# A linear attention stage rewritten in eight equal steps per tile, with every second query unit exponentiated head by head

### Which function is being tuned?

```python
q = einsum('oc,bcn->bon', Wq, x)
kv = einsum('oc,bcn->bon', Wkv, context)
k, v = split(kv, 2, axis=1)
q = softmax(split_heads(q), axis=-2) * scale     # over the 64 of a head
k = softmax(split_heads(k), axis=-1)             # over the 512 positions
v = split_heads(v)
ctx = einsum('bhdn,bhen->bhde', k, v)
out = einsum('bhde,bhdn->bhen', ctx, q).reshape(b, h * e, n)
out = einsum('oc,bcn->bon', Wout, out) + b_out[None, :, None]
mean = mean(out, axis=1, keepdims=True)
var = var(out, axis=1, keepdims=True)
return (out - mean) * rsqrt(var + 1e-05) * g
```

### What was edited?

Every tile is now worked in a span of eight equal steps. In step j TensorE transposes unit j of the keys of tile t, makes the key logits j of tile t+1, transposes queries j of t, and makes query logits j of t+1; the product with the context, the mixes, the output and the transpose back of older tiles have fixed steps. Keys and queries have one PSUM bank each for their transposes (before two shared ones), and the ring of three banks now alternates between keys and queries. The context and the normed rows are rounded a tile earlier, into buffers of their own for each parity of the tile.

The output product is turned over: q is the stationary side and M, 64 columns, the moving one, so that positions come out on the partitions. The transpose of y and its bias pass on ScalarE are gone. The mean over the channels is taken out of the weights G and the bias once, at the start, and the bias is added by VectorE. The mixes contract over 128 rows (half of them zero) instead of 64, and the context product has 128 stationary columns instead of 64.

Of the query units the even ones go as before. For the odd ones VectorE takes only the negated maxima, and ScalarE takes eight exponentials of 64 columns straight from PSUM, each with its head's bias, and each with its sum into qsum.

```diff
-        cs, xs = (sb(x, [P, 2, D], F32R) for x in ("cs", "xs"))
-        wv, wo = sb("wv", [DH0, H0, S]), sb("wo", [DH0, H0, S])
-        G = sb("G", [S, H0, S])
-        bout, gain = sb("bout", [P, 1]), sb("gain", [P, 1])
+        cs, xs = (sb(x, [P, 2, 2, D], F32R) for x in ("cs", "xs"))
+        wv, wo = sb("wv", [DH0, H0, 2, S]), sb("wo", [DH0, H0, S])
+        G, gmean = sb("G", [P, H0, S]), sb("gmean", [P, H0])
+        brow, bmean, gain = sb("brow", [P, S]), sb("bmean", [P, 1]), sb("gain", [P, 1])
...
-        kc = sb("kc", [S, 2, HW])
+        kc = sb("kc", [P, 2, HW])
         M = sb("M", [P, UN, S])
-        y = sb("y", [P, D])
         dev, sq = (sb(x, [P, UN, S]) for x in ("dev", "sq"))
-        cmean, cvar, crstd = (sb(x, [P, UN]) for x in ("cmean", "cvar", "crstd"))
+        cvar, crstd = (sb(x, [P, UN]) for x in ("cvar", "crstd"))
         a_ps = [pb(f"a{i}") for i in range(3)]
-        t_ps = [pb(f"t{i}") for i in range(2)]
+        tk_ps, tq_ps = pb("tk"), pb("tq")
         kc_ps, mt_ps, out_ps = pb("kc"), pb("mt"), pb("out")
-        keys_ps, queries_ps = (lambda i: a_ps[i % 3]), (lambda i: a_ps[(UN + i) % 3])
+        keys_ps, queries_ps = (lambda j: a_ps[2 * j % 3]), (lambda j: a_ps[(2 * j + 1) % 3])
         block = ctx.enter_context(nc.Block())
 
-        LEAD = {"kexp": 1, "qsub": 3, "ktev": 2, "qdev": 2, "tk": 16, "tq": 16, "kcev": 1, "mtev": 1, "added": 1, "lg": 1}
+        LEAD = {"kexp": 1, "qsub": 1, "qexp": 1, "ktev": 1, "qdev": 1, "tk": 16, "kcev": 1, "mtev": 1, "dev": 1}
...
-        def steps(eng, A, Bpart, pair, loaded=False):
-
-            A(0, 0)
-            pair(0, 0)
+        by_head = lambda x: x.rearrange("p (h d) -> p h d", h=H0)
+
+        def spans(eng, step, loaded=False):
+
+            def span(t, u, ahead, new, mid, old, older):
+                for j in range(UN):
+                    step(t, u, j, ahead, new, mid, old, older)
+
+            span(-1, 1, True, True, False, False, False)
+            span(0, 0, True, True, True, False, False)
+            span(1, 1, True, True, True, True, False)
             for x in range(1, 4) if loaded else ():
                 eng.wait_ge(s[f"x{x}"], 16)
-            with eng.Fori(0, TILES // 2 - 1) as it:
+            with eng.Fori(0, TILES // 2 - 2) as it:
                 for u in range(2):
-                    pair(it * 2 + 1 + u, 1 - u)
-            Bpart(TILES - 1, 1)
+                    span(it * 2 + 2 + u, u, True, True, True, True, True)
+            span(LAST - 1, 0, False, True, True, True, True)
+            span(LAST, 1, False, False, True, True, True)
+            span(LAST + 1, 0, False, False, False, True, True)
...
+            def reload(t, u):
+                sp.wait_ge(s["cs_lo"], t * 2 + 4)
+                load_rows(t + 3, 1 - u)
+                sp.wait_ge(s["kc"], t * 2 + 2)
+                load_columns(t + 2, u)
...
+            def step(t, u, j, ahead, new, mid, old, older):
+                if j == 0 and mid:
+                    queries(t, u, UN - 1)
+                if j and new:
+                    queries(t + 1, 1 - u, j - 1)
+                if j == 3 and ahead:
+                    norm(t + 2, u)
+                if j == 4 and old:
+                    squares(t - 1)
+                if j == 6 and old:
+                    scaled(t - 1)
...
-            def query_shift(t, u, i):
-                dve.wait_ge(s["lg"], at("lg", t * 2 * UN + UN + i + 1))
-                heads = queries_ps(i)[:, :].rearrange("p (h d) -> p h d", h=H0)
-                nc.vector.reduce_max(qmax[:, u, i, :], heads, AX.X).then_inc(s["qmax"], 1)
-                dve.wait_ge(s["qmax"], t * UN + i + 1)
-                nc.vector.tensor_tensor(q[:, u, i, :].rearrange("p (h d) -> p h d", h=H0), heads,
-                                        qmax[:, u, i, :].unsqueeze(2).to_broadcast([P, H0, DH0]), ALU.subtract)\
+            def key_max(t, u, j):
+                dve.wait_ge(s["lg"], t * 2 * UN + 2 * j + 1)
+                nc.vector.reduce_max(kmax[:, u, j:j + 1], keys_ps(j)[:, :], AX.X, negate=True).then_inc(s["kmax"], 1)
+
+            def query_shift(t, u, j):
+                dve.wait_ge(s["lg"], t * 2 * UN + 2 * j + 2)
+                heads = by_head(queries_ps(j)[:, :])
+                if j % 2:
+                    nc.vector.reduce_max(qmax[:, u, j, :], heads, AX.X, negate=True).then_inc(s["qmax"], 1)
+                    return
+                nc.vector.reduce_max(qmax[:, u, j, :], heads, AX.X).then_inc(s["qmax"], 1)
+                dve.wait_ge(s["qmax"], t * UN + j + 1)
+                nc.vector.tensor_tensor(by_head(q[:, u, j, :]), heads,
+                                        qmax[:, u, j, :].unsqueeze(2).to_broadcast([P, H0, DH0]), ALU.subtract)\
                     .then_inc(s["qsub"], 1)
 
-            def query_sum(t, u, i):
-                dve.wait_ge(s["qexp"], t * UN + i + 1)
-                nc.vector.reduce_sum(qsum[:, u, i, :], q[:, u, i, :].rearrange("p (h d) -> p h d", h=H0), AX.X)\
-                    .then_inc(s["qsum"], 1)
-                dve.wait_ge(s["qsum"], t * UN + i + 1)
-                nc.vector.reciprocal(qrcp[:, u, i, :], qsum[:, u, i, :]).then_inc(s["qrcp"], 1)
+            def query_sum(t, u, j):
+                dve.wait_ge(s["qexp"], at("qexp", t * UN + j + 1))
+                if j % 2 == 0:
+                    nc.vector.reduce_sum(qsum[:, u, j, :], by_head(q[:, u, j, :]), AX.X).then_inc(s["qsum"], 1)
+                    dve.wait_ge(s["qsum"], t * KC + j // 2 + 1)
+                nc.vector.reciprocal(qrcp[:, u, j, :], qsum[:, u, j, :]).then_inc(s["qrcp"], 1)
...
-                yt = out_ps[:, :].rearrange("p (n m) -> p n m", m=S)
-                dve.wait_ge(s["ytr"], t + 1)
-                nc.vector.reduce_sum(cmean[:, :], yt, AX.X).then_inc(s["csum"], 1)
-                dve.wait_ge(s["csum"], t + 1)
-                nc.vector.tensor_scalar(cmean[:, :], cmean[:, :], 1.0 / S, None, ALU.mult).then_inc(s["cmean"], 1)
-                dve.wait_ge(s["cmean"], t + 1)
-                nc.vector.tensor_tensor(dev[:, :, :], yt, per_channel(cmean), ALU.subtract).then_inc(s["dev"], 1)
+                dve.wait_ge(s["out"], t + 1)
+                nc.vector.tensor_tensor(dev[:, :, :], out_ps[:, :].rearrange("p (n m) -> p n m", m=S),
+                                        brow[:, :].unsqueeze(1).to_broadcast([P, UN, S]), ALU.add).then_inc(s["dev"], 1)
...
+                nc.vector.tensor_tensor(G[:, :, :], products, gmean[:, :].unsqueeze(2).to_broadcast([P, H0, S]),
+                                        ALU.subtract).then_inc(s["g"], 1)
+                dve.wait_ge(s["bmean"], 1)
+                nc.vector.tensor_scalar(brow[:, :], brow[:, :], bmean[:, 0:1], None, ALU.subtract).then_inc(s["brow"], 1)
...
-                nc.vector.scalar_tensor_tensor(c.X[:, t, :], out_ps[:, :], gain[:, 0:1], c.X[:, t, :], ALU.mult, ALU.add)\
+                nc.vector.scalar_tensor_tensor(c.X[:, t, :], mt_ps[:, :], gain[:, 0:1], c.X[:, t, :], ALU.mult, ALU.add)\
...
+            def step(t, u, j, ahead, new, mid, old, older):
+                if j == 0 and older:
+                    add(t - 2)
+                if new:
+                    key_max(t + 1, 1 - u, j)
+                if j == 1 and old:
+                    mixing(t - 1, 1 - u, 1)
+                if j == 5 and mid:
+                    mixing(t, u, 0)
+                if j == 4 and old:
+                    deviation(t - 1)
+                if new:
+                    query_shift(t + 1, 1 - u, j)
+                if j == 0 and mid:
+                    query_sum(t, u, UN - 1)
+                if j and new:
+                    query_sum(t + 1, 1 - u, j - 1)
+                if j == 2 and ahead:
+                    norm(t + 2, u)
+                if j == 3 and ahead:
+                    context_rest(t + 2, u)
+                if j == 4 and ahead:
+                    normed(t + 2, u)
+                if j == 6 and ahead:
+                    normed_rest(t + 2, u)
+                if j == 6 and old:
                     variance(t - 1)
...
+            def query_exp(t, u, j):
+                if j % 2:
+                    act.wait_ge(s["qmax"], t * UN + j + 1)
+                    for h in range(H0):
+                        e = nc.scalar.activation(q[:, u, j, DH0 * h:DH0 * h + DH0], queries_ps(j)[:, DH0 * h:DH0 * h + DH0],
+                                                 ACT.Exp, bias=qmax[:, u, j, h:h + 1], accum_out=qsum[:, u, j, h:h + 1])
+                    e.then_inc(s["qexp"], 1)
+                else:
+                    act.wait_ge(s["qsub"], at("qsub", t * KC + j // 2 + 1))
+                    nc.scalar.activation(q[:, u, j, :], q[:, u, j, :], ACT.Exp).then_inc(s["qexp"], 1)
...
-            def biased(t):
-                c.wait_alone("act", act, s["out"], t + 1)
-                nc.scalar.activation(y[:, :], out_ps[:, :], ACT.Identity, bias=bout[:, 0:1]).then_inc(s["y"], 1)
...
```

(88 more changed lines are left out.)

### Where does the old version spend its time?

The page is one execution under the profiler, slowest core; times in us unless marked ns, Lnnn a source line. Parts: engine busy times, 40 slices in busy tenths (PEclk is TensorE's granted clock), DMA queues, the critical chain, the costliest instruction groups (busy, mean ns, idle before and its releaser), DMA issues. The chain is left out here.

```text
span 3753.0 us, 51359 instructions
## 1 busy us (share of the span) xinstructions
PE 3401.1 (91%) x16992; PEld 2621.4 (70%) x16992; DVE 1991.3 (53%) x3313; ACT 1239.4 (33%) x2647; POOL 1023.7 (27%) x793
## 2 busy tenths in 40 slices
PE   5999789999967869999999999976899999999977
PEld 4888544444435648888888888755688888888754
DVE  6443387888846644545444454555344444444553
ACT  2222156555532213333333333322233333333311
POOL 1322233333320122333233323224222222123120
PEclk8999899999988878999999999987899999999966
DMA  4333400000001111111111111000211111111001
GB/s 141 96 101 95 143 12 12 17 11 11 17 6 45 59 34 32 37 48 36 48 36 48 35 46 36 15 9 3 65 37 53 50 36 53 50 36 50 18 15 45
DMA packets 168740, 162.92 MB, mean 43 GB/s; under 512 B 10576, under 2 KB 142288, under 8 KB 162144
## 3 DMA queue, kind: packets, MB, share of 16 engines
q1 hardware_dynamic: 168672, 162.07, 14.1%
HBM read 123.24 MB, written 38.80 MB: 43 GB/s over the span
## 5 line engine op out<-in xcount | busy, mean ns | idle before, releaser
L843 DVE TENSOR_TENSOR X<-X,at_ps_wo 128x512 f32<-128x512 f32 x256 | 176.0, 688 | 731.0 <-PE at_ps_wo L731 731.0
L675 PE MATMUL at_ps_q<-at_xt_hi,at_wq_hi 128*128 128x512 f32 x1024 | 427.2, 417 | 19.0 <-POOL at_wq_lo L633 19.0
L731 PE MATMUL at_ps_wo<-at_wo_hi,at_ot_hi 128*128 128x512 f32 x1024 | 427.5, 418 | 18.0 <-DVE at_ot_lo L831 17.9
L652 POOL TENSOR_TENSOR at_prob<-at_prob,at_rc 128x1024 f32<-128x1024 f32 x64 | 121.9, 1905 | 1102.3 <-DVE at_rc L875 1102.3
L675 PE MATMUL at_ps_q<-at_xt_lo,at_wq_hi 128*128 128x512 f32 x1024 | 405.3, 396 | 0.0
L675 PE MATMUL at_ps_q<-at_xt_hi,at_wq_lo 128*128 128x512 f32 x1024 | 404.6, 395 | 0.0
L788 ACT CAST at_ot_hi<-at_ps_pv 128x512 fp32r<-128x512 f32 x256 | 150.3, 587 | 764.1 <-PE at_ps_pv L718 763.2
L731 PE MATMUL at_ps_wo<-at_wo_hi,at_ot_lo 128*128 128x512 f32 x1024 | 401.1, 392 | 0.0
L731 PE MATMUL at_ps_wo<-at_wo_lo,at_ot_hi 128*128 128x512 f32 x1024 | 399.6, 390 | 0.0
L695 PE MATMUL at_ps_sc<-at_k,at_q 128*128 128x64 f32 x2048 | 352.4, 278 | 1.7 <-ACT at_q L776 1.7
L695 PEld LDWEIGHTS at_ps_sc<-at_k,at_q 128*128 128x128 f32 x2048 | 304.9, 193 | 21.0 <-ACT at_q L776 2.9
(11 more groups left out here) (274 smaller groups left out, 6851.3 us busy)
## 6 DMA issues: line engine op xcount, KB each, us to landing
at_v_raw<-v_scratch SPq DMA_DIRECT2D x256, 128.0 KB, 3.0
v_scratch<-kv_vsb SPq DMA_DIRECT2D x32, 512.0 KB, 3.6
kT_scratch<-kv_kts SPq DMA_DIRECT2D x32, 512.0 KB, 4.1
at_wq_raw<-wq_dram SPq DMA_DIRECT2D x16, 1024.0 KB, 5.2
at_k<-kT_scratch SPq DMA_DIRECT2D x64, 256.0 KB, 2.7
at_wo_raw<-wo_dram SPq DMA_DIRECT2D x16, 1024.0 KB, 5.7
kv_kts<-wkv_dram SPq DMA_DIRECT2D x4, 1024.0 KB, 5.8
kv_ct<-ctxT_dram SPq DMA_DIRECT2D x16, 256.0 KB, 4.4
```

Of the source, the lines that this page charges most:

```text
L652: nc.gpsimd.tensor_tensor(half, half, over_keys(rc[:, :]), ALU.mult).then_inc(s["prob"], 1)
L675: mm = nc.tensor.matmul(q_ps[h % 2][:, :, :], w[:, r, h, :], x[:, r, 512 * (j % SLOTS):512 * (j % SLOTS) + 512], start=r == 0 and i == 0, ...
L731: mm = nc.tensor.matmul(wo_ps[:, :], x[:, t % 2, h, :], w[:, h, :], start=h == 0 and i == 0, stop=h == GROUP - 1 and i == 2)
L843: nc.vector.tensor_tensor(tile, tile, wo_ps[:, :], ALU.add).then_inc(s["xacc"], 1)
```

### What were the times without the change?

| | |
|---|---|
| time, median of 3 runs | 3748.14 us (3738.13 to 3751.94) |
| time of the profiled execution | 3754.68 us |
| its span | 3753.0 us |
| busy over the span | PE 91%, PEld 70%, DVE 53%, ACT 33%, POOL 27% |
| linear stage, 600 to 700 us | PE busy 94.25, DVE 79.41, ACT 61.46, POOL 30.52 us |
| linear stage, 700 to 800 us | PE busy 92.77, DVE 83.53, ACT 56.28, POOL 36.07 us |
| linear stage, 900 to 1000 us | PE busy 92.86, DVE 81.89, ACT 59.65, POOL 32.56 us |
| granted clock in 500 to 1050 us | 1.00 |
| the mixes (lin_ps_mt) in 600 to 1000 us | 160 instructions, busy 23.1 us |
| transposes of y and of dev, same stretch | 40 each, busy 6.0 us each |

### What happened to the run time?

The kernel needs nearly the same time, 0.36% more.

| | before | after |
|---|---|---|
| time, median of 7 runs | 3748.14 us (3738.13 to 3751.94) | 3760.27 us (3755.64 to 3766.30) |
| ratio to before | | 1.0036, 95% interval 1.0023 to 1.0049 |
| span of the profiled execution | 3753.0 us | 3758.7 us |
| first of the 16 additions to X in the stage starts at | 551.78 us | 562.40 us |
| fourteenth addition | 1054.55 us | 1085.04 us |

The kernel is 12 us slower, a third of a per cent. In the two traces the stage ends 11.9 us later: its first addition comes 10.6 us later, thirteen tiles take 19.9 us more, and its end, the last two additions, gives 18.6 us back (41.2 us instead of 59.8). The two profiled executions as wholes differ by only 5.7 us, as that of the kernel before took 3754.68 us, more than any of its seven timed runs. The stage before ends at 1114 us, later than the 1050 to 1100 us given above.

What follows compares the result with a forecast made beforehand. TensorE sets the pace in the linear stage: its work falls from 35.3 to 34.0 us a tile, waits for ScalarE add 3.6, giving 37.6 as now; so no change, 3750 us, range 3710 to 3795.

Steps and rivals of the forecast that it cites:

- The frame: Linear stage: TensorE's work falls from 35.3 to 34.0 us a tile; ScalarE's odd query units take 3.6 back.
- TensorE's saving: Per tile: y's four transposes go (0.6 us), the output product falls from 8.5 to 7.7; 35.3 becomes about 34.0.
- steps 0 and 4: Steps where TensorE's own length is only 2.9 us, under ScalarE's floor of about 4.7; 3.6 us a tile lost there.
- heavy step: ScalarE's key copy, eight heads, key's exponential and query copy, about 5.1 us; puts about 4.7 under steps 0, 2, 4, 6.
- my 7.7: Output product per tile: 64 matmuls of 64 columns at about 0.12 us, 7.7 us against 8.5 before.
- My way to slower: 64-column heads cost 3.9 us a unit, heavy steps 5.3, a tile 39.5, kernel about 3778; slower by over 0.5%: 0.33.

Runs made afterwards that it cites:

- two edits worth 71 and 37 us alone: Against the changed kernel: unit 7's heads ahead of the key copy, 3689.32 us; variance and scaling in step 5 instead of 6, 3723.62 us; both, 3710.61 us.

### Why was the prediction right, and where its steps were wrong?

The forecast was no change: 3750 us within 3710 to 3795. Measured were 3760.27 us, ratio 1.0036 (1.0023 to 1.0049). The frame held: TensorE gets less work, and waits for ScalarE's eight-headed units give it back. That the number came out so near was luck: TensorE's saving was over four times what I took it for, the waits were larger too and lay elsewhere, and the end of the stage, which I had not reckoned with, hid most of the difference.

**The main cause.** TensorE's work falls by 5.8 us a tile, from 36.3 to 30.5, and its waits and its time at the lower clock rise by 7.3, from 2.4 to 9.7; a tile takes 40.20 us instead of 38.67. Most of what was lost was lost at the border of two tiles, where the first key logits need the PSUM bank of query unit 7, an odd unit that ScalarE reads in eight pieces behind a copy that itself waits for TensorE. With the heads moved from the odd to the even units, ScalarE's work unchanged, the kernel took 3668.5 us, 92 less; with only the order of the heads and the copy swapped in step 0, it took 3689.3 us, 71 less. The 21 us between the two are not taken apart.

**Where to find the loss.** I put it under steps 0 and 4, with a floor of 4.7 us under each heavy step, because the next query transposes wait for ScalarE's query copy. That wait exists but is small: 0.4 us at a time, 4.1 us in ten tiles. Step 4 took TensorE 2.66 us, its bare length, and only the step behind it was longer, 4.84 us instead of 3.56. In step 0 the loss is there, but by another wait. I overlooked that the ring of banks starts anew in each tile, which makes the last unit of one and the first of the next neighbours in one bank. It could be read from the diff: sixteen units are not a multiple of three banks, and the code waits there for all query exponentials of the tile before. The kernel before has the same neighbours, but there VectorE's subtraction frees the bank, and its trace shows no wait for it.

**What the border costs.** Start to start, the first key logits came 3.70 us after the key transposes instead of 0.36. The transposes back waited 1.59 us for the scaled deviation. And with these waits, at each border, TensorE's granted clock fell to 0.50, the lower of its two levels (1.2 of 2.4 GHz), which I had not reckoned with. The changed kernel, stretch by stretch:

```profile
712.00:720.00 8.00, 7.96 (x53) 6.26 (x52) 7.71 (x15) 5.75 (x23) 3.11 (x3) 1.00 0.00 0
720.00:726.00 6.00, 2.04 (x15) 1.46 (x14) 2.16 (x5) 3.56 (x17) 3.17 (x3) 0.90 0.00 0
726.00:731.00 5.00, 4.30 (x10) 2.80 (x11) 1.99 (x3) 1.90 (x8) 0.00 (x0) 0.50 0.00 0
731.00:740.00 9.00, 9.00 (x58) 7.42 (x57) 5.59 (x13) 6.76 (x26) 2.30 (x3) 0.97 0.19 58
```

TensorE worked for only 2.04 of the 6 us ahead of the fall. From the key logits at 726.70 to the next transposes at 731.13 it then took 4.43 us for what takes 2.3 at full clock. The Trainium skill, page "TensorE: Matmul & The Clock Gate", section "HAM oscillation — how this bites in real kernels", describes such a case, a matmul loop whose wait for data in every round makes the next round start at the low clock; this trace, with waits for other engines, agrees. In the kernel with the heads on the even units, 3668.5 us, the same part of the tile shows:

```profile
726.00:731.00 5.00, 3.90 (x24) 3.14 (x25) 3.04 (x7) 2.76 (x7) 2.00 (x2) 1.00 0.00 0
```

**TensorE's work.** I expected 35.3 us a tile to become 34.0. Counted in the changed kernel from start to start at full clock, a step without output takes 2.66 us, one with a mix 3.56, one with output 4.40, and the transposes back 0.47; two, two, four and one of them make 30.5 us. A tile before took 38.67 us (I had 37.6, from a count of instructions) with waits of 1.48 and 0.92, so 36.3 of work. The saving was 5.8 us a tile where I had 1.3. The output product came to 1.73 us for 16 instructions, 6.9 us a tile, near my 7.7; the larger part I had not seen, and it is told in the last section.

**The eight heads.** I estimated 3.3 us a unit from the sum of mean durations. They start every 0.29 us, so a unit takes 2.3: an exponential (328 ns) and its read (221 ns) overlap with their neighbours.

**The sum.** 30.5 us of work, 3.3 for the bank, 1.8 start to start for the transposes back, 2.1 for the clock, and about 1.6 for shorter waits on ScalarE's heads and copies in the middle of the tile make 39.3 of the 40.2 measured. This border is one of the shorter ones. Over twelve tiles of the trace, the stretch from the transposes back to the key transposes of step 1 takes 9.0 us on average, against 3.1 with no wait at full clock, and the rest of the tile 31.4 against 27.4: 5.8 and 4.0 us lost, which with the 30.5 make 40.3. Against 38.67 before, that is 1.5 us more, 20 us in thirteen tiles, and the shorter end of the stage hides most of it. My way to slower had named the duration of the heads; the tile did become longer than I forecast, but by waits, with heads that were cheaper than forecast (2.3 us a unit, not 3.3 or 3.9).

### What carries over to other kernels?

When units rotate over a number of buffers that does not divide their count, look at the seam: the last unit of a round and the first of the next can share a buffer, and the slowest reader must not be the one that holds it. Give the slow form of the work to the other units first. Here that choice alone, odd or even, was worth 92 us of 3760, with as many instructions of each kind on every engine. And gains of edits to one chain need not add: two edits worth 71 and 37 us alone gave 50 together, as an edit also moves the work of the engines beside it.

### What did the runs show of the hardware?

**The product with a stationary operand of 64 columns between others of 128 took longer than the one with 128.** TensorE before, logits, context product with 64 stationary columns, transposes:

```profile
705.87 0.40 PE L1962 MATMUL lin_ps_a<-lin_w_lo,lin_xs 128*128 128x512 f32 x1
706.19 1.07 PE L2001 MATMUL lin_ps_kc<-lin_kT,lin_cxt 128*64 128x512 f32 x2
707.20 0.66 PE L1988 MATMUL lin_ps_t<-ident,lin_q 128*128 128x128 f32 x4
```

After, where the same product has 128:

```profile
701.21 0.39 PE L1973 MATMUL lin_ps_a<-lin_w_lo,lin_xs 128*128 128x512 f32 x1
701.44 1.02 PE L2002 MATMUL lin_ps_kc<-lin_kT,lin_cxt 128*128 128x512 f32 x2
702.30 1.89 PE L2024 MATMUL lin_ps_out<-lin_M,lin_qT 128*128 128x64 f32 x16
```

From the logits to the product it is 0.32 us before and 0.23 after, and from the product to the next instruction 1.01 and 0.86. That is 0.24 us a visit. The context product alone has eight visits a tile, 1.9 us; the output before had eight more with the same starts (0.31 and 1.01 us), and if they too paid 0.24, it was 3.8 us, an estimate. The mixes, with 64 rows before and 128 after, went from 1.08 to 0.89 us for eight instructions. So a product that computes twice as many values, half of them unused, is the faster one. The Trainium skill, page "TensorEngine Tiling (Array Packing)", section "Tiling Modes", says that changing the tiling mode drains TensorE; the numbers agree with that, though no run here changed the column count alone.

**Small exponentials with an accumulator overlap.** 64 columns have a mean of 328 ns and their read 221, yet a pair starts every 0.29 us.

**VectorE and GpSimd hold each other up.** In two edits of the changed kernel that differ only in the step of the variance on VectorE and of the scaling on GpSimd, the two instructions that make the remainder of xs took 1053 ns on average with these in step 6 and 1379 in step 5, and one of 8 columns 172 and 564 ns. The means hide single cases. In the kernel before, with GpSimd idle beside them, every instruction of xs from 600 to 1000 us took 684 to 689 ns. With the variance in step 6 the first of the two starts 0.05 us ahead of GpSimd's normalization of q and still takes 685 ns, and GpSimd's takes 1541 instead of 1044. The next takes 1419 ns and ends 0.55 us after GpSimd's. With the variance in step 5 the first starts while GpSimd scales the deviation, takes 1337 ns and ends 0.54 us after it, and the second runs beside the normalization and takes 1421. The small one runs beside a normalization too, and ends 0.03 us after it. VectorE's maxima of 512 columns, which read PSUM, kept their 0.68 us beside GpSimd. This is read from the timelines of a few runs and was not tried by itself.
